# Attention on two 64-row tiles of TensorE's array: products split by rows, projections in pairs

### Which function is being tuned?

```python
xn = _layernorm(x, axis=-1)
q = einsum('bse,hde->bshd', xn, Wq) + bq      # 16 heads of 64
k = einsum('bse,hde->bshd', xn, Wk) + bk
v = einsum('bse,hde->bshd', xn, Wv) + bv
scores = (einsum('bqhd,bkhd->bhqk', q, k) + causal_mask) * inv_scale
s = einsum('bhqk,bkhd->bqhd', softmax(scores, axis=-1), v)
g = silu(fp4_ffn(xn))                          # weights and activations quantized in blocks of 16
x = x + s * g
```

### What was edited?

Every product of attention but the transposes is made of half-height ones, at array rows 0 to 63 (UP) and 64 to 127 (DN). Two that stand side by side write different PSUM banks. Value products: in the first half head 0 takes one half of the keys and head 1 the other, in the second half they swap. Projections: Q and K of 512 tokens together in banks 6 and 7, half of the rows each, then swapped; V likewise for two token tiles. Before each swap TensorE waits for its own first half. The filler stops at a swap until its next call. The first half of the values now stands ahead of the scores of two steps later. Identity, mask, ones and bias rows are laid out so that both halves of the partitions hold what they need, by more and smaller loads.

```diff
-    ident = const("ident", [128, 128], BF16, 256)
+    idm = const("idm", [128, 256], BF16, 512)
+    mkm = const("mkm", [128, 256], BF16, 512)
     identf = const("identf", [128, 128], F32, 512)
-    maskd = const("maskd", [128, 128], BF16, 256)
-    ones = const("ones", [1, 128], BF16, 256)
-    bvr = const("bvr", [1, D], BF16, 2048)
+    ones = const("ones", [128, 128], BF16, 256)
+    bvr = const("bvr", [128, D], BF16, 2048)
...
+        k_zr = done_by(G.memset(bvr[:], 0.0), p.pod)
         load_wv(0)
-        for t, h in ((ident, "ident"), (maskd, "maskd"), (bvr, "bv_row")):
-            k_cast = done_by(G.dma_start(out=t[:], in_=dram[h].ap()), p.cst1, 16)
+        for r in range(2):
+            for c in range(2):
+                for t, h in ((idm, "ident"), (mkm, "maskd")):
+                    k_cast = done_by(G.dma_start(
+                        out=t[64 * r:64 * r + 64, c * 128:(c + 1) * 128],
+                        in_=dram[h].ap()[64 * c:64 * c + 64, :]), p.cst1, 16)
+        after(G, k_zr)
...
+        SWAP = "swap"
...
-        def proj_qk(hp, qt, which):
-            b = misc()
+        UP, DN = slice(0, 64), slice(64, 128)
+
+        def proj_qk(hp, qt):
             busy[0] = True
-            after(T, k_misc.get(b), k_wqk[hp])
+            after(T, k_misc.get(6), k_misc.get(7), k_wqk[hp])
             if hp == 0:
                 after(T, *(k_xT[i] for i in range(4 * qt, 4 * qt + 4)))
-            for j in range(ND):
-                inst = T.matmul(pq[b][:],
-                                wqk[hp % 2][:, which * D + j * 128:which * D + (j + 1) * 128],
-                                xnT[:, j * S + qt * 512:j * S + (qt + 1) * 512],
-                                start=(j == 0), stop=(j == ND - 1))
-                if j < ND - 1:
-                    yield 1.0
-            k_pd[hp] = done_by(inst, p.ted)
-            after(A, k_pd[hp], k_init)
-            dst, bias, scl = ((qT, bqs, 0.125), (kT, bks, 1.0))[which]
-            k = done_by(A.activation(dst[hp % 2][:, qt * 512:(qt + 1) * 512], pq[b][:],
-                                     AF.Identity, bias=bias[:, hp:hp + 1], scale=scl), p.sed)
-            k_misc[b] = k
-            (k_q, k_k)[which][hp, qt] = k
+            w_ = wqk[hp % 2]
+            for first in (True, False):
+                for j in range(ND):
+                    x_ = slice(j * S + qt * 512, j * S + (qt + 1) * 512)
+                    pair_ = ((6, 0, UP), (7, 1, DN)) if first else ((7, 1, UP), (6, 0, DN))
+                    for b, which, rows_ in pair_:
+                        inst = T.matmul(
+                            pq[b][:], w_[rows_, which * D + j * 128:which * D + (j + 1) * 128],
+                            xnT[rows_, x_], start=(first and j == 0),
+                            stop=(not first and j == ND - 1),
+                            tile_position=(rows_.start, 0))
+                    if j < ND - 1:
+                        yield 1.0
+                k_half = done_by(inst, p.ted)
+                if first:
+                    yield SWAP
+                    after(T, k_half)
+            k_pd[hp] = k_half
+            for which in range(2):
+                after(A, k_pd[hp], k_init)
+                dst, bias, scl = ((qT, bqs, 0.125), (kT, bks, 1.0))[which]
+                k = done_by(A.activation(dst[hp % 2][:, qt * 512:(qt + 1) * 512],
+                                         pq[6 + which][:], AF.Identity,
+                                         bias=bias[:, hp:hp + 1], scale=scl), p.sed)
+                k_misc[6 + which] = k
+                (k_q, k_k)[which][hp, qt] = k
             busy[0] = False
             yield 1.0
 
         def proj_v(g, i):
-            b = misc()
             busy[0] = True
-            after(T, k_misc.get(b), k_wv[g], k_cast, k_init)
+            after(T, k_misc.get(6), k_misc.get(7), k_wv[g], k_cast, k_init)
             if g == 0:
-                after(T, k_xT[i])
-            for j in range(ND):
-                T.matmul(pq[b][:, 0:256], xnT[:, j * S + i * 128:j * S + (i + 1) * 128],
-                         wv[:, j * 256:(j + 1) * 256], start=(j == 0), stop=False)
-                yield 0.5
-            k_vd[g] = done_by(T.matmul(pq[b][:, 0:256], ones[:],
-                                       bvr[:, g * 256:(g + 1) * 256],
-                                       start=False, stop=True), p.ted)
-            after(A, k_vd[g], k_init)
-            k = done_by(A.activation(
-                strided_ap(vs[g % 2], i * 260, [[65, 4], [1, 64]]),
-                pq[b][:, 0:256].rearrange("p (h c) -> p h c", h=4), AF.Identity), p.sed)
-            k_misc[b] = k
-            k_v[g, i] = k
+                after(T, k_xT[i], k_xT[i + 1])
+            for first in (True, False):
+                pair_ = ((6, i, UP), (7, i + 1, DN)) if first else ((7, i + 1, UP), (6, i, DN))
+                for j in range(ND):
+                    for b, tok, rows_ in pair_:
+                        inst = T.matmul(
+                            pq[b][:, 0:256],
+                            xnT[rows_, j * S + tok * 128:j * S + (tok + 1) * 128],
+                            wv[rows_, j * 256:(j + 1) * 256],
+                            start=(first and j == 0), stop=False,
+                            tile_position=(rows_.start, 0))
+                    if not first or j < ND - 1:
+                        yield 0.5
+                if first:
+                    k_half = done_by(inst, p.ted)
+                    yield SWAP
+                    after(T, k_half)
+            for b, tok, rows_ in pair_:
+                inst = T.matmul(pq[b][:, 0:256], ones[rows_, :],
+                                bvr[rows_, g * 256:(g + 1) * 256],
+                                start=False, stop=True, tile_position=(rows_.start, 0))
+            k_vd[g] = done_by(inst, p.ted)
+            for b, tok in ((6, i), (7, i + 1)):
+                after(A, k_vd[g], k_init)
+                k = done_by(A.activation(
+                    strided_ap(vs[g % 2], tok * 260, [[65, 4], [1, 64]]),
+                    pq[b][:, 0:256].rearrange("p (h c) -> p h c", h=4), AF.Identity), p.sed)
+                k_misc[b] = k
+                k_v[g, tok] = k
...
-            n = 0
             for qt in range(4):
-                for which in range(2):
-                    yield from proj_qk(nx, qt, which)
-                    n += 1
-                    if n >= 2 and vt:
-                        yield from proj_v(g, vt.pop(0))
-            for i in vt:
-                yield from proj_v(g, i)
+                yield from proj_qk(nx, qt)
+                if vt:
+                    yield from proj_v(g, vt.pop(0))
+                    vt.pop(0)
...
-                for hd in range(2):
-                    inst = T.matmul(pq[b + hd][:, c:c + 128], ident[:], maskd[:],
-                                    start=False, stop=True)
+                for half in range(2):
+                    for hd in range(2):
+                        e = slice(64 * hd, 64 * hd + 64)
+                        inst = T.matmul(pq[b + hd][:, c:c + 128],
+                                        idm[e, half * 128:(half + 1) * 128],
+                                        mkm[e, half * 128:(half + 1) * 128],
+                                        start=False, stop=(half == 1),
+                                        tile_position=(64 * hd, 0))
...
+        k_v1 = {}
+
+        def values(n, second):
             hp, qt, kc = STEPS[n]
             c, w = shape(n)
             u = hp * 4 + qt
-            after(T, k_ex[n], k_v[hp // 2, kc], k_init)
-            if kc == 0:
-                after(T, k_sT.get(u - 1))
+            straight = (n + second) % 2 == 0
+            if second:
+                after(T, k_v1[n])
+            else:
+                after(T, k_ex[n], k_v[hp // 2, kc], k_init)
+                if kc == 0:
+                    after(T, k_sT.get(u - 1))
             for hd in range(2):
+                rows_ = UP if (hd == 0) == straight else DN
                 o = kc * 260 + (2 * (hp % 2) + hd) * 65
-                inst = T.matmul(pq[4 + hd][0:65, c:512], vs[hp // 2 % 2][:, o:o + 65],
-                                ex[n % 3][:, hd * 512 + c:(hd + 1) * 512],
-                                start=(kc == 0), stop=(kc == 4 * qt + 3))
-            k_av[n] = done_by(inst, p.ted)
+                inst = T.matmul(pq[4 + hd][0:65, c:512], vs[hp // 2 % 2][rows_, o:o + 65],
+                                ex[n % 3][rows_, hd * 512 + c:(hd + 1) * 512],
+                                start=(kc == 0 and not second),
+                                stop=(kc == 4 * qt + 3 and bool(second)),
+                                tile_position=(rows_.start, 0))
+            if second:
+                k_av[n] = done_by(inst, p.ted)
+            else:
+                k_v1[n] = done_by(inst, p.ted)
...
+                b = 6 + hd
...
-        def filler(cost, until=None):
```

(57 more changed lines are left out.)

### What does the profiler show before the change?

One profiled execution on the slowest core, in us unless ns is written; L12 is line 12 of the kernel. 1 busy time (PEld: TensorE's weight loads), 2 busy tenths in 40 slices (PEclk: granted clock), 3 DMA queues, 4 the chain that ended last, 5 costly groups with the idle time before them and its releaser, 6 DMA issues.

```text
span 2478.6 us, 32220 instructions; the slowest of 8 cores (2441.7 to 2478.6 us)
## 1 busy us (share of the span) xinstructions
PE 1897.3 (77%) x10048; PEld 918.8 (37%) x10048; DVE 1133.5 (46%) x1589; ACT 799.0 (32%) x1056; POOL 283.7 (11%) x268
## 2 busy tenths in 40 slices
PE   1599999988488988888702673979877988977868
PEld 0244444433233433433301332545435544533322
DVE  3457777778466766666524430100100010137745
ACT  1567677777222222222105121112102201213422
POOL 1200000000000000000015510001001100015524
PEclk9799999998789999999855786999889999988989
DMA  6644556549433333322286518598789789647546
GB/s 151 162 111 122 125 121 128 117 113 205 102 87 89 83 83 92 89 62 79 58 262 131 191 47 128 106 178 137 145 152 169 137 154 158 144 144 238 170 119 206
DMA packets 315749, 328.10 MB, mean 132 GB/s; under 512 B 200384, under 2 KB 249792, under 8 KB 314944
## 3 DMA queue, kind: packets, MB, share of 16 engines
q1 hardware_dynamic: 254112, 214.67, 33.5%
q0 software_dynamic: 60752, 100.81, 22.9%
q10 hardware_dynamic: 720, 10.49, 1.3%
HBM read 283.05 MB, written 70.78 MB: 143 GB/s over the span
## 4 chain that ended last, share of the span: by engine, by line
PE 40%; DVE 17%; DMA 13%; SPq 12%; issue 7%; ACT 6%; DVEq 3%; another core or an unknown queue 1%; POOL 1%; ACTq 0%; POOLq 0%
SPq L1926 10%; PE psum L1988 8%; PE psum L1873 7%; PE psum L527 5%; PE psum L416 4%; DMA e_b2b<-b_row 4%; PE psum L501 3%; PE psum L1961 3%; DVE a_qb L361 3%; DMA e_xt<-x 2%; DVE a_bm L342 2%; PE psum L2107 2%; PE psum L751 2%; DVE a_hh L742 2%; DVE a_hh L349 2%
## 5 line engine op out<-in xcount | busy, mean ns | idle before, releaser
L1988 PE MATMUL psum<-e_ring,e_hTe 128*128 128x512 bf16 x1280 | 292.3, 392 | 77.7 <-DVE e_ost L1998 65.1
L734 PE MATMUL psum<-a_wgu,a_xqT 128*128 128x512 bf16 (+1 forms) x1536 | 318.2, 367 | 39.2 <-issue 25.5
L514 ACT ACTIVATE a_ex<-psum 128x1024 bf16<-128x1024 f32 (+1 forms) x320 | 282.4, 896 | 133.9 <-PE psum L507 71.1
L1998 DVE TENSOR_TENSOR e_ost<-psum,e_b2b 128x512 f32<-128x512 f32 x80 | 53.4, 688 | 589.8 <-DMA e_b2b<-b_row 356.9
L1961 PE MATMUL psum<-e_xTe,e_ring 128*128 128x320 bf16 x2048 | 282.2, 301 | 38.8 <-DMA e_xTe<-xs 38.8
L1971 ACT ACTIVATE e_hTe<-psum,e_b1s 128x640 bf16<-128x640 f32 x128 | 101.7, 795 | 508.2 <-PE psum L1961 508.1
L751 PE MATMUL psum<-a_wdT,a_hqT 128*128 128x512 bf16 x704 | 188.0, 432 | 82.5 <-DMA a_hqT<-a_qb 82.5
L1961 PEld LDWEIGHTS psum<-e_xTe,e_ring 128*128 128x128 bf16 x2048 | 201.3, 98 | 119.8 <-issue 39.3
L734 PEld LDWEIGHTS psum<-a_wgu,a_xqT 128*128 128x128 bf16 x1536 | 151.2, 99 | 201.1 <-issue 54.7
L1988 PEld LDWEIGHTS psum<-e_ring,e_hTe 128*128 128x128 bf16 x1280 | 127.5, 100 | 241.3 <-issue 101.5
L416 PE MATMUL psum<-a_xnT,a_wqk 128*128 128x512 bf16 x512 | 148.4, 391 | 67.5 <-DMA a_xnT<-a_xnb 67.5
(11 more groups left out here) (166 smaller groups left out, 2215.8 us busy)
## 6 DMA issues: line engine op xcount, KB each, us to landing
e_ring<-w1T POOLq DMA_DIRECT2D x32, 1024.0 KB, 31.0
e_ring<-w2T POOLq DMA_DIRECT2D x32, 1024.0 KB, 23.7
a_row<-wgu SPq DMA_DIRECT2D x44, 512.0 KB, 4.1
os<-e_ost SPq DMA_DIRECT2D x40, 512.0 KB, 3.4
e_xt<-x SPq DMA_DIRECT2D x32, 512.0 KB, 7.5
a_row<-wd_flat SPq DMA_DIRECT2D x22, 512.0 KB, 4.5
xs<-e_zero ACTq DMA_DIRECT2D x5, 2048.0 KB, 30.6
e_wfq<-wabcd_t SPq DMA_DIRECT2D x20, 512.0 KB, 5.7
```

The source lines that it names most:

```text
L514: k_ex[n] = done_by(A.activation(pair(ex[n % 3], c, 512, 2, w), pair(pq[2 * (n % 2)], c, 512, 2, w), AF.Exp), p.sed)
L734: inst = T.matmul(pq[b + gu][:, 0:hw], xqT[t % 2][:, j * 128:(j + 1) * 128], wgu[:, o + j * hw:o + (j + 1) * hw], start=(j == 0), stop=(j ...
L1988: inst = T.matmul(pq[b][:], hTe[:, hc * CAP + blk * 128: hc * CAP + (blk + 1) * 128], ring[4 + hc // 4][:, (hc % 4) * D + half * 512: (hc ...
```

### What were the times without the change?

| | us |
|---|---|
| median of 3 runs | 2520.58 |
| lowest and highest run | 2489.21, 2552.92 |
| the profiled execution, its own time | 2480.16 |
| its span (slowest core) | 2478.6 |
| TensorE, VectorE, ScalarE busy in the span | 1897.3, 1133.5, 799.0 |
| first and last projection of Q or K starts (L416) | 42.1, 558.6 |

### What was expected?

TensorE was taken to bound the kernel from about 80 to 617 us. Saving 56 us less 32 us of bank waits, net about 24, plus some 8 hidden, gave 2520.6 - 32 = 2488 us, 8 times in 10 between 2445 and 2530.

### What happened to the run time?

The kernel now needs 4.8% more time.

The changed kernel takes 2609.21 us (median of 10 runs) against 2488.14 us before (median of 10 runs): a ratio of 1.0484, 95% interval 1.0441 to 1.0527. It is slower by some 121 us. (The ratio compares only the executions in which no die fell to a clearly lower clock and a longer time than the other; the medians are over all ten.) The profiled execution took 2595.32 us, its span is 2593.8 us.

What follows compares the result with a forecast made beforehand.

Steps and rivals of the forecast that it cites:

- Saved mode changes: In attention's steps, no more switching between whole array and 64-row tiles: 0.20 us a step, 56 us over 280 steps saved.
- Waits for the two banks: At paired projections, the next waits until ScalarE empties both banks: 0.7 us per Q and K pair, 0.3 per V, 32 us.
- 8 us off these 32: In attention, some 8 us regained if half the bank waits fall where TensorE waited for ScalarE anyway.
- the last head pair: Last head pair, without projections: VectorE is busy 17.7 of 20 us, so no saving was counted.
- The earlier statistics of x: Near the start, computing them earlier may win some 8 us.
- the longer list of loads: More small loads cost about as much as the some 8 us that the earlier statistics may win.
- The way to the other side: In attention's half-height pairs, weight loads not hidden: 0.32 us a pair, some 100 us slower, 2620 us; slower by over 2%: 0.12.

### Why was the prediction wrong?

The prediction said 2488 us, 32 less than the 2520.6 it started from, with a range of 2445 to 2530. The kernel takes 2609.21 us, 121 more than the 2488.14 of the ten runs before it. (The 2520.6 was the median of three runs and 32 us too high, so that the forecast was in effect one of no change.)

The main cause of the measured outcome: a projection in two half-height products ties up both spare PSUM banks, and TensorE stands until ScalarE, and after transposes VectorE, has emptied both. A head pair (the time from the first scores of one to those of the next, in head pairs 1 to 5) took 65.7 us before and 81.8 us after. With ScalarE's copies taken from elsewhere, so that no bank waits for ScalarE, it took 69.1 us. With the projections alone put back to whole-height products it took 67.9 us.

- **Saved mode changes, 0.20 us a step, 56 us in all: the mechanism was right.** Before, scores held TensorE for 0.32 us, after the change 0.22 us, and pairs follow every 0.109 us (256 columns), so both halves' weight loads are hidden. The Trainium skill, page "TensorEngine Tiling (Array Packing)", section "Key Properties", says that a change of tiling mode drains TensorE; the 0.105 and 0.095 us that the trace before shows at each change agree. The mask's products, which have no wait in TensorE's queue between them and the scores, came 0.32 us after them before and 0.22 us after the change, so the loss is there without such waits. But the saving didn't reach the end. Even with the banks free and the repeated waits gone a head pair took 64.0 us, only 1.7 us under the 65.7 before, not the 8 us that 40 steps of 0.20 make: in five head pairs TensorE then stood 28.3 us for VectorE, which empties the same banks after transposes.
- **Waits for the two banks, 0.7 us for each Q and K pair, 0.3 us for each V pair, 32 us in all: this is the step that failed.** The kind was right and the size was not. In five head pairs TensorE idled 25.6 us for V copies (15 times, 1.7 us each), 16.4 us for Q copies ahead of transposes (15 times, 1.1 us) and 14.5 us for K copies (5 times, 2.9 us); a further 3.9 us stood behind V copies ahead of transposes. That is 60 us, in 40 stands behind 40 pairs, where such waits came to 12 us before. So 48 us were added, and the prediction's terms give 20 us for the same head pairs (20 pairs of Q and K at 0.7, 20 pairs of V tiles at 0.3). It named the exponential that ScalarE often does first, but its prices left no room for it: in the stand looked at, an exponential of 1.02 us and two copies, 0.66 us together, made TensorE stand 1.82 us behind a V pair priced at 0.3. It let scores and values cover a part, where the next projection came right behind. And it had no term for the transposes, ahead of which a projection under way is finished, so that they wait for its copies with nothing to do meanwhile. It also took 8 us off these 32 as half of them being hidden; half would have been 16.
- **The clock: not in the sum.** From head pair 1 to 5 it was 1.00 throughout before, and a mean of 0.94 after, at the cost of some 5 us a head pair (an estimate: 6% of 81.8). 10 of the 13 low stretches on the slowest core began within 3 us of the end of a stand of 1.1 to 2.9 us, the other three had none over 0.43 us in the 3 us before. With the banks free the mean was 0.99.
- **TensorE's own queue: not in the sum.** The first half of the values now stands ahead of the scores, and a step has 8 waits, mostly 0.106 us apart. With the repeated ones left out a head pair took 77.5 us instead of 81.8, and with the banks free as well 64.0 instead of 69.1.
- **The swaps, which were not priced**: where each product changes to the other half of the rows, TensorE waits for its own first half. They cost 2.9 us a head pair, their waits in the queue included (78.9 without them).
- **Head pair 7 and the start.** Nothing was counted for the last head pair; it takes 54.8 us instead of 48.7 (these are medians of the cores). It was back at 47.3 with the values put back to whole height, and at 47.0 with the repeated waits left out. The earlier statistics of x and the longer list of loads were set against each other; attention starts 2.5 us later, 5 on the slowest core. Head pair 0 takes 150.2 us instead of 126.0, for the same main cause: with the banks not waiting for ScalarE it took 126.8, with the projections put back 131.1.
- **The way to the other side was named as unhidden weight loads, 2620 us.** The time came close to it by luck, the cause did not: loads are hidden. (What the banks, the queue and the swaps each cost overlaps, so that they don't add up to the 16.1 us by which a head pair grew. What the clock cost on its own was not tested.)

### What carries over to other kernels?

Two products side by side on row tiles wrote a bank each here, so a stage that alternated between two banks has none left to alternate with: before pairing, count who empties the banks, what stands ahead of it in its queue, and what TensorE can do meanwhile. A saving of 0.1 us at each change of mode is undone by one stand of 1.7 us every seventeen changes. Look at the waits in TensorE's own queue too, once products get short: a satisfied wait that repeats an earlier one wasn't free here (0.106 us).

### What did the runs show of the hardware?

- A wait that an earlier one had already met took mostly 0.106 us of TensorE's queue from one to the next (0.051 us as recorded). Leaving out these repeated ones changed the gap between values and scores from 7.4 to 1.0 us in a head pair.
- Weight loads are hidden though both halves of the array are at work: 8 pairs of 256 columns in 0.87 us, each with two loads of 0.093 us. The Trainium skill, page "TensorE: Matmul & The Clock Gate", section "The mechanism", says in one place that a load is pulled ahead of products in flight when its row group doesn't conflict or when it goes to the background weight buffer, and in another that it overlaps them only when the row group differs. Here the next load of the same rows started while that half was at work, so for this kernel the second doesn't hold; the measurement decides.
- The same skill, page "TensorEngine Tiling (Array Packing)", section "Restrictions and Gotchas", says that different row tiles write different PSUM banks and that row tiling raises the pressure on PSUM. That this kernel used a bank for each agrees, but no run tried one bank for both. The pressure had a price here: 12.7 us of the 81.8 of a head pair.
- The clock fell behind short stands. After one of 2.88 us that ended at 352.93 us it fell at 354.4 us from the full to the half level (2.4 to 1.2 GHz) for 3.4 us. The row of that stretch (window 354.50 to 358.00; columns: length, busy time of TensorE, its weight loads, VectorE, ScalarE and GpSimd, granted clock, DMA share, GB/s) has TensorE busy all the while at a clock of 0.52:

```profile
354.50:358.00 3.50, 3.50 (x30) 2.37 (x28) 0.00 (x0) 1.91 (x2) 0.00 (x0) 0.52 0.21 41
```

  Stands of 0.8 us, of which the kernel before had ten ahead of its transposes, cost it no low stretch in head pairs 1 to 5; the kernel with the projections put back had three low stretches, each behind one of 0.8 us. What tips it was not tested.
